# Decoder layer: score products of one head group in turn with one chunk's value products

## The edit

Before, TensorE ran the four score groups of unit u, its states, and then the four chunks of unit u-1. Now the first score group of unit 0 is issued ahead of the loop, and the loop issues one score group and then one chunk in turn: in step u come groups 1, 2 and 3 of unit u and group 0 of unit u+1, each followed by one chunk of unit u-1; the states of unit u come after group 3. The plan of PSUM banks follows the same order. The programs of VectorE, ScalarE and GpSimd, and the number and the form of the products, are as they were.

```diff
@@ plan_psum
+    job(("s", 0, 0), "p_ready", 1)
     for u in range(NS + 1):
-        if u < NS:
-            for g in range(HG):
-                job(("s", u, g), "p_ready", HG * u + g + 1)
-            for half in range(2):
-                job(("kv", u, half), "raw_ready", last_state(u, half) + 1)
+        for n in range(HG * u + 1, HG * u + HG + 1):
+            if n < HG * NS:
+                job(("s", n // HG, n % HG), "p_ready", n + 1)
+            if n % HG == HG - 1 and u < NS:
+                for half in range(2):
+                    job(("kv", u, half), "raw_ready", last_state(u, half) + 1)
@@ TensorE
-            def scores(u):
+            def scores(u, g):
...
-                for g in range(HG):
-                    key = ("s", u, g)
-                    room(pe, key)
...
+                key = ("s", u, g)
+                room(pe, key)
...
+            scores(0, 0)
             for u in range(NS + 1):
-                if u < NS:
-                    scores(u)
-                    chunk_states(u)
-                if u >= 1:
-                    for c in range(SC * (u - 1), SC * u):
-                        retained(c)
+                for n in range(HG * u + 1, HG * u + HG + 1):
+                    if n < HG * NS:
+                        scores(n // HG, n % HG)
+                    if n % HG == HG - 1 and u < NS:
+                        chunk_states(u)
+                    if u >= 1:
+                        retained(n - HG - 1)
```

More of the change, by code:

```diff
@@ L705, in scores @@
                 pe.wait_ge(sem("qd_ready"), u // SB + 1)
-                for g in range(HG):
-                    key = ("s", u, g)
-                    room(pe, key)
[L709 to L718, removed]
+                key = ("s", u, g)
+                room(pe, key)
+                rows32 = slice(32 * g, 32 * g + 32)
+                for i in range(SC):
+                    at = slice(CS * (SC * u + i), CS * (SC * u + i + 1))
+                    for r in range(2):
+                        for wk, wq in PARTS:
+                            last = nc.tensor.matmul(bank(key)[:, (2 * i + r) * CS:(2 * i + r + 1) * CS],
+                                                    KE[rows32, wk, SC * u + i, 2 * r:2 * r + 2, :].rearrange(
+                                                        "p j s -> p (j s)"),
+                                                    QP[rows32, wq, at], start=(wk == wq == 0), stop=(wk == 1))
+                done(key, last)
             def chunk_states(u):
```

## The program it belongs to

```python
def step(S, qkv_t):
    q_t, k_t, v_t = qkv_t
    S = gamma[None, :, None, None] * S + k_t[..., :, None] * v_t[..., None, :]
    o_t = jnp.einsum('bhd,bhde->bhe', q_t, S)
    return (S, o_t)
...
y = _retnet_scan(q, k, v, gam)
y = _group_norm(y, gn_w, gn_b).reshape(Bx, Tx, Dx)
y = g * y
x = x + y @ Wo.T
```

## Where the time went without the edit

| | |
|---|---|
| runs | 354.24, 352.87, 361.9 us; median 354.24 |
| the profiled execution | 357.62 us, span 355.5 us |
| mean granted TensorE clock in it | 0.853 |
| TensorE matmul busy | 265.5 us (75%) |
| TensorE weight load busy | 204.9 us (58%) |
| VectorE busy | 237.9 us (67%) |
| ScalarE busy | 137.4 us (39%) |
| GpSimd busy | 124.8 us (35%) |

### Its profile

How to read it: one execution, slowest core, us unless ns; L and a number is a source line. 1 busy time by engine, 2 the same in 40 slices (tenths; PEclk the granted TensorE clock), 3 DMA queues, 4 the chain that set the end, 5 groups by cost and what they waited for, 6 DMA issues and landing times.

```text
span 355.5 us, 7609 instructions
## 1 busy us (share of the span) xinstructions
PE 265.5 (75%) x2959; PEld 204.9 (58%) x2959; DVE 237.9 (67%) x678; ACT 137.4 (39%) x281; POOL 124.8 (35%) x169
## 2 busy tenths in 40 slices
PE   0699999999987589798999989775569978650000
PEld 0386888999977447584778974442437756420000
DVE  2779967998896687678688548777734452230794
ACT  2568465332432075735645521000006243320535
POOL 9026242385558420000012121000652567263850
PEclk9999579967969699999999967999569999895555
DMA  7900000000001900000001121000000000004304
GB/s 209 401 1 3 3 2 4 5 2 5 2 4 28 411 37 1 0 3 0 0 2 30 31 59 17 0 3 0 2 21 19 6 0 20 15 5 135 101 0 118
DMA packets 15394, 15.13 MB, mean 43 GB/s; under 512 B 3936, under 2 KB 14304, under 8 KB 14720
## 3 DMA queue, kind: packets, MB, share of 16 engines
q1 hardware_dynamic: 14080, 13.95, 11.8%
q0 software_dynamic: 1280, 0.71, 0.9%
HBM read 11.10 MB, written 5.64 MB: 47 GB/s over the span
## 4 chain that ended last, share of the span: by engine, by line
PE 25%; DVE 21%; issue 5%; ACT 3%; another core or an unknown queue 3%; DMA 2%; POOL 1%; ACTq 0%; SPq 0%; POOLq 0%; DVEq 0%
PE ring L663 3%; PE ring L974 3%; PE ring L879 3%; DVE stats L1455 2%; PE ring L982 2%; PE ring L865 2%; DVE VZB L1670 2%; PE ring L928 2%; DVE P L1631 1%; PE ybank L879 1%; PE ybank L974 1%; DVE mv L1458 1%; DVE KD L1765 1%; DVE idx L1687 1%
## 5 line engine op out<-in xcount | busy, mean ns | idle before, releaser
L618 POOL DMA_INDIRECT VZB<-rows_dram,idx x20 | 20.5, 1025 | 50.4 <-DVE idx L1687 43.0
L747 PE MATMUL ybank<-PB,VZB 128*128 128x64 bf16 x768 | 35.0, 210 | 1.9 <-DVE PB L1336 1.9
L747 PEld LDWEIGHTS ybank<-PB,VZB 128*128 128x128 bf16 x768 | 34.4, 113 | 2.8 <-DVE PB L1336 2.2
L1140 ACT CAST PB<-P 128x512 bf16<-128x512 f32 x32 | 19.8, 618 | 31.7 <-DVE P L1406 31.6
L551 POOL TENSOR_TENSOR SM<-SR,C 128x128 f32<-128x128 f32 x28 | 14.9, 531 | 36.5 <-DVE SR L1425 16.6
L1219 ACT ACTIVATE M<-ring,VC 128x320 f32<-128x320 f32 x11 | 5.4, 527 | 55.6 <-remote 49.6
L627 POOL DMA_INDIRECT ys_dram<-PB,SM x20 | 20.2, 1011 | 16.5 <-DVE SM L1708 6.0
L598 POOL TENSOR_TENSOR GT<-QD,mv 128x512 f32<-128x512 f32 x3 | 3.1, 1045 | 62.7 <-DVE mv L1458 62.7
L714 PE MATMUL ring<-QT,BIG 32*128 32x64 bf16 x768 | 24.4, 197 | 0.8 <-DVE QD L1311 0.8
L1406 DVE TENSOR_TENSOR P<-ring,M 128x512 f32<-128x512 f32 x32 | 21.7, 682 | 4.9 <-PE ring L714 4.9
L714 PEld LDWEIGHTS ring<-QT,BIG 32*128 32x128 bf16 x768 | 23.3, 98 | 2.5 <-issue 1.0
(11 more groups left out here) (286 smaller groups left out, 685.5 us busy)
## 6 DMA issues: line engine op xcount, KB each, us to landing
BIG<-ew_dram SPq DMA_DIRECT2D x2, 2048.0 KB, 10.2
ys_dram<-X SPq DMA_DIRECT2D x2, 1024.0 KB, 7.8
W<-w_dram SPq DMA_DIRECT2D x1, 1124.0 KB, 8.3
X<-x_dram SPq DMA_DIRECT2D x4, 256.0 KB, 6.3
KD<-ys_dram SPq DMA_DIRECT2D x4, 256.0 KB, 4.4
Hb<-ys_dram SPq DMA_DIRECT2D x4, 256.0 KB, 4.9
out_dram<-HT SPq DMA_DIRECT2D x4, 256.0 KB, 2.3
rows_dram<-GT SPq DMA_DIRECT2D x3, 256.0 KB, 2.5
```

Of the source, the lines that this page charges most:

```text
L618: nc.gpsimd.indirect_dma_start(out=XE[:, pair_slot(r, k), :], out_offset=None, in_=rows, in_offset=bass.IndirectOffsetOnAxis(ap=idx[:, r, ...
L747: last = nc.tensor.matmul(y, VS[:, u % 2, i, wv, r, :], PP[:, wp, HG * (u % 2) + g, at:at + CS], start=(c % TC == 0 and r == wv == wp == 0 ...
L1140: nc.scalar.copy(PP[:, 0, n % 8, :], P32[:, n % 3, :]).then_inc(sem("phi_ready"), 1)
```

## Timing with the edit

New time over old: 1.0954, so slower.

The changed kernel takes 393.79 us (median of 10 runs, 384.61 to 395.06) against 355.2 us before (10 runs, 351.73 to 361.9), 38.6 us more. Both kernels have faster and slower executions; by the faster ones alone the ratio is 1.0954, with a 95% interval of 1.0849 to 1.106, that is 9.5% slower, and the two executions that were profiled are of the slower ones. The profiled execution has a span of 392.6 us and a mean granted TensorE clock of 0.785, where it was 355.5 us and 0.853.

What follows compares the result with a forecast made beforehand. TensorE and VectorE were taken as both nearly full in the retention stage, feeding each other. New waits of 7.8 us, 4.5 after the half clock hides some, less 0.7 gave about +3.8 us: 358 us, range 350 to 366.

Steps and rivals of the forecast that it cites:

- the sum: Retention stage: 4.5 us of new TensorE waits less 0.7 us given back to VectorE, about +3.8 us.
- The step that failed: Retention stage: where the granted clock is 0.5, TensorE's own work doubles and hides about half of 7.8 us, leaving 4.5.
- Lost cover: First chunk of a unit: less TensorE work ahead of its low part; units 3 to 7 lose 7.8 us at full clock.
- the five places named: New waits for low parts: units 4 and 6 together 4.8 us, units 3, 5 and 7 perhaps 1 us each.
- the old wait of 1.66 us at unit 7: Among TensorE's old waits for low parts in the retention stage, 1.9 us in all, forecast to stay.
- The product time: TensorE at full clock in the retention stage: 0.67 us a score group, 0.95 from one chunk's value products to the next.
- The gain for VectorE: First score group goes ahead of the gate products, for which VectorE waited 4.9 us; worth about 0.7 us.
- The strongest way to the other side: Retention stage: idle gaps leave TensorE more full clock, a unit costing 7 us, not 10; VectorE starts units earlier; 350 us.

## Afterwards

### Why the prediction was wrong

The forecast was 358 us, with 350 to 366 as the range, and measured were 393.79 us. The direction and one mechanism were right; the size was not, +38.6 us by the medians in place of +3.8, since the largest effect of the change wasn't in the sum.

**The main cause: TensorE's granted clock.** In the retention stage it was 0.80 on average before and is 0.59 now (1.0 is 2.4 GHz, 0.5 is 1.2 GHz). The stage took 77.8 us before and takes 117.0 now; what follows it did not grow. Over the stage the matmul side was busy 75.5 us before and 109.7 us now, with the same products. Multiplied by the clock that is 60.4 and 64.7 us of full-clock work. At the old clock the new work would have taken 64.7 / 0.80 = 80.9 us. So of the 39.2 us by which the stage grew, about 29 are the clock (109.7 less 80.9), about 5 are extra work where products on 32 rows and on 128 rows follow each other, and 5 are idle time. This division is reckoned from stage means, so each part is good to a few us. That the clock follows the score products is shown by a run: with the order left as changed, but each score product on 128 partitions and not on 32 (which makes other output values), the clock was 1.00 from 50 to 117 us and the kernel took 362.84 us. Some 6 of those 31 us regained are the cheaper passages between the two kinds of product. With that same edit in the kernel before (351.0 us) the new order is 9.2 us longer in the stage, and not 39.2.

**The step that failed** took the granted clock of the kernel before as given. The prediction said that where the clock is 0.5 TensorE's own work doubles and hides half of the new waits, and kept the share of such stretches. The rows of the kernel before show when its clock rose and fell. In the stretches of 1 us here (their start and end, their length, busy us and number of products of TensorE, and the granted clock as the third number from the end) a block of four chunks ends at 80.4 us, score products run from 80.43 to 83.1, then states, and from 83.7 the next chunks:

```profile
79.00:80.00 1.00, 1.00 (x21) 1.00 (x21) 0.79 (x3) 0.00 (x0) 0.75 (x3) 0.50 0.00 0
80.00:81.00 1.00, 1.00 (x29) 0.91 (x27) 0.97 (x2) 0.00 (x0) 0.83 (x2) 0.76 0.00 0
82.00:83.00 1.00, 1.00 (x42) 0.99 (x38) 1.00 (x3) 0.62 (x1) 0.00 (x0) 1.00 0.08 16
83.00:84.00 1.00, 1.00 (x19) 0.84 (x16) 1.00 (x2) 0.46 (x1) 0.00 (x0) 0.94 0.00 0
84.00:85.00 1.00, 1.00 (x21) 1.00 (x18) 1.00 (x3) 0.42 (x2) 0.00 (x0) 0.50 0.03 8
```

TensorE was busy through all of it. The clock rose at the end of a block of value products, on 128 rows, and fell after a block of score products, on 32 rows. So it went in the whole stage: it rose at 50, 80, 87 and 108 us, each time in or right after a block of chunks, and its falls at 36, 74, 84 and 101 us came in or right after score products. Not every block of scores brought a fall: those at 54, 63 and 90 us did not. With one chunk after each score group there was no such block of chunks left, and from 74 to 118 us the clock stayed at 0.50. With two score groups and then two chunks it came back at 89 and 116 us: 0.78 in the stage and 369.69 us. The rows per product and the places of the falls stood in the trace before the change was made.

What the alternation is seen to do is to keep the clock from coming back, more than to take it down. In the changed kernel score groups and chunks ran in turn at 2.4 GHz from 62 to 71.5 us. The clock fell at 73.8 us, behind an idle 2.25 us, and rose only at 118 us, in products of another kind on 128 rows; it fell again at 121.5 us, within an idle 2.35 us, and stayed down for 27 us. In the kernel before, the falls at 74, 84 and 101 us had no such idle time ahead of them. And the same idle 2.25 us brought no fall with all products on 128 rows, nor with two score groups and two chunks in turn. So the idle time alone doesn't bring the clock down either.

The Trainium skill (TensorE: Matmul & The Clock Gate, section on the HAM clock gate) says that the clock is halved by default and that sustained activity of TensorE releases it, and it warns of idle gaps between bursts. The trace agrees that what TensorE does sets the clock, and both falls of the changed kernel after 60 us came with an idle stretch. It does not agree that a stream without gaps is enough to raise the clock: 44 us with 43.99 busy stayed at 0.50, while the run with all products on 128 rows idled 15.3 us of its stage and had 0.96. Here the measurement decides.

**Lost cover: right in kind, and nearly in size at full clock.** Cover is the work that TensorE has to do while an operand is being made. The prediction said that the first chunk of a unit needs the last low part of the unit before, that less stands in front of it now, and that this costs 7.8 us before the clock hides half. With the score products on 128 partitions in both orders, and so with the clock at 0.96 and 0.98 in the stage, the new order is longer by 9.2 us in the stage and TensorE waits 11.7 us for low parts in place of 3.0. Of the 11.7 us 7.7 lie where the prediction had them, at units 4 to 7 (1.9, 1.3, 2.5 and 1.9 us). In the changed kernel itself the waits are 4.9 us against 1.9, as TensorE at half clock is mostly behind VectorE, and they lie mostly elsewhere: of the five places named (units 3 to 7) unit 6 alone waited, 2.35 us, the rest fell at the start of the stage, and the old wait of 1.66 us at unit 7, which was to stay, was gone. So the half clock hid more than the half that was taken, and it costs far more than it hides.

**The product time** was taken as 0.67 us for a score group and 0.95 for a chunk, 1.62 together, whatever the order. In turn it is 1.86 us at full clock, and 1.65 with all products on 128 rows. The Trainium skill (TensorEngine Tiling (Array Packing), section Tiling Modes) says that a change of the tiling mode, which goes by the rows and columns a product uses, drains TensorE. The trace agrees that such changes cost time, 0.21 us for the two in a pair (1.86 less 1.65). This was small beside the clock, some 5 us.

**A wait that was not seen:** the first score group of unit 3 now stands ahead of the five context banks, so the next group waits 2.25 us for its bank (six go round). It was behind this wait that the clock fell at 73.8 us.

**The gain for VectorE** was put at 0.7 us. VectorE's waits for scores went from 4.9 us to 26.5, mostly because TensorE was slow: with the score products on 128 partitions in the new order they were 8.2 us.

**The strongest way to the other side** was that idle gaps would leave more of the stage at the full clock. The clock went the other way: the idle stretches of over 2 us at 72 and 121 us came with its falls.

What stays open: how much of the mixture's effect comes from the rows of the score products and how much from the passages between the two kinds. In the block order, with two passages a unit, the rows, almost alone, took the clock of the stage from 0.80 to 0.98; for the mixed order no run held one and changed the other. No run took only the 2.25 us wait for a bank away from the changed kernel, so it isn't known how long the clock would have stayed up after 71.5 us without it. A kernel with one score group and one chunk in turn and as much cover as before wasn't tried.

### What to carry to other kernels

Before two kinds of product are mixed on TensorE, look up in the trace, microsecond by microsecond, after which of them the granted clock falls and after which it rises: a block of products on all rows can be what brings the clock back, and with products on few rows spread evenly through it the clock can stay down once it has fallen. In this kernel that cost some 29 of 39 us, with TensorE idle for only 7.3 of 117 us. A fall is then dear by how long it lasts, 44 and 27 us here. When one order changes two things, as clock and cover here, run both orders with the suspected property taken out (here the rows of the score products), so that what is left of the difference prices the other.

### What was not expected of the hardware

- A TensorE stream busy for 43.99 of 44 us stayed at 1.2 GHz throughout, and a stream with 2 us without any product stayed at 2.4 GHz; they differ in the rows of the score products (32 and 128).
- The same alternation of products on 32 and on 128 rows ran at 2.4 GHz from 62 to 71.5 us and, behind an idle 2.25 us, at 1.2 GHz from 74 to 118 us.
- One more bf16 product of 128 by 128 weights and 512 columns in front of each score group, 32 in all, left the clock as it was (0.61 in the stage against 0.59) and cost 6.5 us by the medians.
- A score group of 24 products on 32 rows and a chunk take 1.86 us in turn, against 1.62 in blocks of their own kind and 1.65 in turn with all products on 128 rows, at full clock.
